# A grouped convolution and two attention layers on eight cores: loads issued behind taps, the norm shift on GpSimd, six fillers for eight, another order in the first two tiles, and the convolution's bias added to x by GpSimd

**Profiler page.** One profiled execution on the slowest core, in us unless ns is written; L12 is line 12 of the kernel. 1 busy time (PEld: TensorE's weight loads), 2 busy tenths in 40 slices (PEclk: granted clock), 3 DMA queues, 4 the chain that ended last, 5 costly groups with the idle time before them and its releaser, 6 DMA issues.

```text
span 243.8 us, 8182 instructions; the slowest of 8 cores (239.4 to 243.8 us)
## 1 busy us (share of the span) xinstructions
PE 221.6 (91%) x3538; PEld 132.0 (54%) x3538; DVE 198.9 (82%) x429; ACT 141.2 (58%) x233; POOL 153.2 (63%) x145
## 2 busy tenths in 40 slices
PE   0779999999998997999999869999997999999995
PEld 0337774444445574665656546566654556576563
DVE  1776485972997799899989999998998789798964
ACT  2122003037505495979779576977957597885930
POOL 9111004431614668887778688877868789788891
PEclk9999889988988999999999999999997999999999
DMA  6954615000400000000000000000001001010012
GB/s 146 293 178 129 170 30 191 0 0 8 167 0 3 0 7 0 3 5 0 3 3 3 3 0 3 4 4 3 3 0 46 33 15 43 3 46 29 21 46 86
DMA packets 5507, 10.50 MB, mean 43 GB/s; under 512 B 736, under 2 KB 3040, under 8 KB 5472
## 3 DMA queue, kind: packets, MB, share of 16 engines
q1 hardware_dynamic: 5472, 9.98, 13.6%
HBM read 7.88 MB, written 2.10 MB: 41 GB/s over the span
## 4 chain that ended last, share of the span: by engine, by line
PE 76%; DVE 5%; ACT 5%; POOL 5%; issue 4%; DMA 3%; SPq 1%; ACTq 0%; POOLq 0%; DVEq 0%
PE pair L292 21%; PE pair L280 12%; PE pair L237 9%; PE pair L334 9%; PE pair L324 7%; PE pair L306 7%; PE pair L250 6%; PE pair L257 4%; DMA XR<-xr 3%; ACT C L451 3%; POOL RA L826 2%; DVE KT L656 1%; POOL RA L831 1%; ACT XN L391 1%; POOL KZ L838 1%
## 5 line engine op out<-in xcount | busy, mean ns | idle before, releaser
L451 ACT ACTIVATE C<-pair 32x512 f32<-32x512 f32 x62 | 41.9, 675 | 36.9 <-PE pair L306 36.4
L292 PE MATMUL pair<-wq_sb,XN 128*128 128x512 f32 x128 | 60.9, 620 | 0.0
L826 POOL TENSOR_TENSOR RA<-RA,RB 128x512 f32<-128x512 f32 x32 | 40.7, 1279 | 20.6 <-DVE RB L629 20.4
L441 ACT ACTIVATE V<-VT 32x512 f32<-32x512 f32 x64 | 40.2, 629 | 7.3 <-DVE VT L648 6.3
L831 POOL TENSOR_TENSOR RA<-RA,peak 128x512 f32<-128x512 f32 x32 | 33.9, 1062 | 9.9 <-DVE peak L637 9.9
L292 PEld LDWEIGHTS pair<-wq_sb,XN 128*128 128x128 f32 x128 | 23.8, 195 | 26.8 <-issue 25.3
L391 ACT ACTIVATE XN<-X,norm 128x256 f32<-128x256 f32 (+1 forms) x36 | 21.8, 659 | 27.9 <-DVE norm L515 27.9
L280 PE MATMUL pair<-wq_sb,XN 128*32 128x256 f32 x512 | 33.8, 408 | 4.1 <-ACT XN L391 4.1
L627 DVE TENSOR_TENSOR RA<-pair,rope_sb 128x512 f32<-128x512 f32 x32 | 21.8, 681 | 11.5 <-PE pair L292 9.1
L334 PE MATMUL pair<-o_sb,wl_sb 128*128 128x256 f32 x120 | 29.9, 392 | 0.0
L257 PE MATMUL pair<-ones 128*128 128x512 f32 x42 | 22.0, 675 | 7.7 <-DMA XR<-xr 7.7
(11 more groups left out here) (68 smaller groups left out, 301.6 us busy)
## 6 DMA issues: line engine op xcount, KB each, us to landing
XR<-xr SPq DMA_DIRECT2D x8, 306.0 KB, 8.1
X<-x SPq DMA_DIRECT2D x4, 512.0 KB, 6.0
y<-lin_sb SPq DMA_DIRECT2D x7, 256.0 KB, 2.3
wq_sb<-wq SPq DMA_DIRECT2D x2, 768.0 KB, 5.5
w_sb<-w SPq DMA_DIRECT2D x1, 640.0 KB, 8.8
wl_sb<-wl SPq DMA_DIRECT2D x2, 256.0 KB, 5.9
w_sb<-w SPq DMA_DIRECT2D x1, 256.0 KB, 2.9
rope_sb<-rope SPq DMA_DIRECT2D x1, 256.0 KB, 6.0
```

Source lines behind the costliest of these rows:

```text
L292: last = pe.matmul(pairs[0][:, u * BANK:(u + 1) * BANK], XN[t.batch][:, k, t.j * C + u * P:t.j * C + (u + 1) * P], wq_sb[:, t.layer, k, C: ...
L441: last = act.activation(V4[rows, tb], VT[t.t % 2][rows], ACT.Copy)
L451: last = act.activation(C4[rows, cg, :, 0:D].rearrange("p a e b -> p a b e"), CT[rows, :].rearrange("p (s b e) -> p b s e", s=S, b=TB), AC ...
L826: pool.tensor_tensor(ra, ra, RB[w][t.t % 2][:], ALU.add).then_inc(add_done[w], 1)
```

**Old kernel.**

| | before |
|---|---|
| time, median of 2 runs | 246.82 us (246.05 to 247.59) |
| the profiled execution's own time | 245.9 us |
| its span on the slowest core (core 1) | 243.8 us |
| spans of the eight cores | 239.4 to 243.8 us |
| mean granted TensorE clock, cores 0 to 3 and 4 to 7 (medians) | 0.967 and 0.987 |
| busy: TensorE, VectorE, GpSimd, ScalarE | 91%, 82%, 63%, 58% |

**Task.**

```python
def _L0_conv_ref(x, W, b):            # 8 groups, 3x3, pad 1
    out = lax.conv_general_dilated(x, kernel, window_strides=(1, 1), padding=[(1, 1), (1, 1)], feature_group_count=8, ...)
    out = out + b.reshape(-1)[None, :, None, None]
    out = out.reshape(B, G, gout, L).transpose(0, 1, 3, 2)
    return out.reshape(B, G * gout, Ho, Wo)

def _L1_conv_ref(x, weight, bias):
    return jnp.einsum('oi,nihw->nohw', weight, x) + bias[:, 0][None, :, None, None]

def _L2_conv_ref(x, w_qkv, w_lin, b_lin, n_heads):      # _L3_conv_ref is the same
    xt = jnp.transpose(x.reshape(b, c, n), (0, 2, 1))
    q, k, v = jnp.split((xt @ w_qkv.T).reshape(b, n, n_heads, 3 * d_head), 3, axis=-1)
    q = jax.nn.softmax(_rope(q), axis=-1) * scale
    k = jax.nn.softmax(_rope(k), axis=-2)               # -2 is the axis of the heads
    context = jnp.einsum('bnhd,bnhe->bnde', k, v)
    o = jnp.einsum('bnhd,bnde->bnhe', q, context)
    o = jnp.transpose(o, (0, 1, 3, 2)).reshape(b, c, hh, ww)
    return jnp.einsum('bchw,oc->bohw', o, w_lin[:, :, 0, 0]) + b_lin[None, :, None, None]

x = x + _L0_conv_ref(_gn(x), L0_conv_W, L0_conv_b)
x = x + _L1_conv_ref(_gn(x), L1_conv_weight, L1_conv_bias)
x = x + _L2_conv_ref(_gn(x), L2_conv_w_qkv, L2_conv_w_lin, L2_conv_b_lin, 16)
x = x + _L3_conv_ref(_gn(x), L3_conv_w_qkv, L3_conv_w_lin, L3_conv_b_lin, 16)
```

**Change tried.**

- The tap of ones goes. `b0` holds the convolution's bias in the order in which the output is read, and GpSimd adds it to each half of x (`add_bias`) once it has landed and before the convolution's output is added.
- The loads of x, of the pointwise weights and of the first attention weights are issued one by one, each after a given tap (`after_tap`), and the query, key and value weights in two halves.
- VectorE negates the group means; GpSimd multiplies them by the inverse root (the norm's shift), which VectorE did.
- GpSimd adds batch 1's second half after the four pointwise sums of batch 0.
- Six fillers stand before the first tile in place of eight.
- The order in the first two tiles changes on TensorE, VectorE and GpSimd.

```diff
--- before.py
+++ after.py
...
@@ -82,7 +82,8 @@
         rope_sb = sb("rope_sb", [P, 2, TOK4, U, 2, D])
         b1_sb = sb("b1_sb", [P, CH])
         bl_sb = sb("bl_sb", [P, 2, CH])
-        w0_sb = sb("w0_sb", [P, PIECES, TAPS + 1, CG])
+        w0_sb = sb("w0_sb", [P, PIECES, TAPS, CG])
+        b0_sb = sb("b0_sb", [P, CH, CG])
         ones = sb("ones", [P, BANK])
         w1_sb = sb("w1_sb", [P, CH, C])
         wq_sb = sb("wq_sb", [P, 2, CH, 3 * C])
...
@@ -181,9 +185,11 @@
 
         @block.sync
         def _(sp):
-            def load_x(b):
-                for m in range(CH):
-                    sp.dma_start(X[:, b, m, :], x[b, m * P:(m + 1) * P, :]).then_inc(x_loaded[b][m], 16)
+            def load_x(b, m):
+                sp.dma_start(X[:, b, m, :], x[b, m * P:(m + 1) * P, :]).then_inc(x_loaded[b][m], 16)
+
+            def after_tap(b, tap):
+                sp.wait_ge(taps_done, b * TAPS + tap + 1)
 
             def load_pieces(b):
                 for q in range(PIECES):
@@ -193,14 +199,23 @@
             sp.dma_start(w0_sb[:], w0).then_inc(w0_loaded, 16)
             load_pieces(1)
             sp.wait_ge(x_norm_ready, 1)
-            load_x(0)
-            sp.wait_ge(taps_done, 1)
+            sp.dma_start(b0_sb[:], b0).then_inc(b0_loaded, 16)
+            load_x(0, 0)
+            after_tap(0, 1)
+            load_x(0, 1)
+            after_tap(0, 4)
             sp.dma_start(w1_sb[:], w1).then_inc(w1_loaded, 16)
             sp.dma_start(b1_sb[:], b1).then_inc(w1_loaded, 16)
-            load_x(1)
-            sp.wait_ge(taps_done, 2)
-            sp.dma_start(wq_sb[:, A], wq[:, A]).then_inc(attn_loaded[A], 16)
+            after_tap(0, 6)
+            load_x(1, 0)
+            after_tap(0, 8)
+            load_x(1, 1)
+            for m in range(CH):
+                after_tap(1, 2 + 2 * m)
+                sp.dma_start(wq_sb[:, A, m], wq[:, A, m]).then_inc(attn_loaded[A], 16)
+            after_tap(1, 6)
             sp.dma_start(rope_sb[:], rope).then_inc(attn_loaded[A], 16)
+            after_tap(1, 8)
             sp.dma_start(wl_sb[:, A], wl[:, A]).then_inc(attn_loaded[A], 16)
             sp.dma_start(bl_sb[:], bl).then_inc(attn_loaded[A], 16)
             sp.wait_ge(kv_done, 1)
@@ -226,19 +241,17 @@
                 pe.wait_ge(x_normed_act, (b + 1) * 2)
                 pe.wait_ge(x_normed_dve, (b + 1) * 2)
                 pe.wait_ge(w0_loaded, 16)
-                for tap in range(TAPS + 1):
+                for tap in range(TAPS):
                     kh, kw = divmod(tap, K)
                     for q in range(PIECES):
                         m, c = divmod(q, 2)
                         for g in range(GH):
                             r = quadrant(g, q)
                             rows = slice(r * CG, (r + 1) * CG)
-                            image = XR[b][rows, q, kh:kh + ROWS, kw:kw + WW] if tap < TAPS else ones[rows, :]
+                            image = XR[b][rows, q, kh:kh + ROWS, kw:kw + WW]
                             last = pe.matmul(CV[b][m][g * CG:(g + 1) * CG, c * BANK:(c + 1) * BANK], w0_sb[rows, q, tap, :],
-                                             image, start=tap == 0, stop=tap == TAPS, tile_position=(r * CG, g * CG))
-                    if tap == 4:
-                        last.then_inc(taps_done, 1)
-                last.then_inc(conv_done, 1)
+                                             image, start=tap == 0, stop=tap == TAPS - 1, tile_position=(r * CG, g * CG))
+                    last.then_inc(taps_done, 1)
 
             def pointwise(b):
                 for m in range(CH):
@@ -264,7 +277,7 @@
             pe.wait_ge(w1_loaded, 32)
             pointwise(0)
             pe.wait_ge(ts_done[1], B)
-            keep_clock(8)
+            keep_clock(6)
 
             def q(t):
 
@@ -335,7 +348,7 @@
                                          o_sb[t.t % 2][:, :, u, :], start=u == 0, stop=u == U - 1)
                 last.then_inc(lin_done, 1)
 
-            pe.wait_ge(attn_loaded[A], 16 * 4)
+            pe.wait_ge(attn_loaded[A], 16 * 5)
             first, second, third = TILES[0:3]
             kv(first)
             q(first)
@@ -343,8 +356,8 @@
             kv(second)
             context(first)
             q(second)
+            kv(third)
             attend(first)
-            kv(third)
             q(third)
             pe.wait_ge(attn_loaded[Bs], 16 * 2)
             for t in TILES[1:]:
...
@@ -506,11 +519,9 @@
                 last.then_inc(mv_done, 1)
                 dve.wait_ge(mv_done, e + 1)
                 dve.tensor_scalar(group_ve[:, e], group_mv[:, e, 1], GN_EPS, None, ALU.add).then_inc(ve_done, 1)
+                dve.tensor_scalar(group_neg[:, e], group_mv[:, e, 0], -1.0, None, ALU.mult).then_inc(neg_done, 1)
 
             def gn_end(e):
-                dve.wait_ge(rstd_done, e + 1)
-                dve.scalar_tensor_tensor(out=group_norm[:, e, 1], in0=group_mv[:, e, 0], scalar=-1.0, in1=group_norm[:, e, 0],
-                                         op0=ALU.mult, op1=ALU.mult).then_inc(shift_done, 1)
                 dve.wait_ge(shift_done, e + 1)
                 dve.transpose(norm[:, e], group_norm[:, e].unsqueeze(3).to_broadcast([P, 2, TB, 8])).then_inc(norm_ready, 1)
 
...
@@ -566,14 +575,14 @@
 
                 if b:
                     dve.wait_ge(res_done, m + 1)
-                dve.wait_ge(conv_done, b + 1)
+                dve.wait_ge(taps_done, (b + 1) * TAPS)
                 dve.transpose(TS[:, m, :].rearrange("p (w o) -> p w o", w=WW),
                               CV[b][m][:].rearrange("p (h w) -> p w h", h=HH)).then_inc(ts_done[m], 1)
 
             def add_traded(b, m):
 
                 dve.wait_ge(ts_done[m], b + 1)
-                dve.wait_ge(x_loaded[b][m], 16)
+                dve.wait_ge(b0_done, b * CH + m + 1)
                 dve.tensor_tensor(X[:, b, m, :], X[:, b, m, :], TS[:, m, :], ALU.add).then_inc(res_done, 1)
 
             def conv0_stats(b, m):
...
@@ -719,36 +728,41 @@
             pointwise_sum(1, 3)
             transpose_k(first)
             transpose_q(first)
+            rotate(second, KEY)
             pointwise_stats(1, 2)
-            rotate(second, KEY)
+            transpose_v(second)
+            peaks(second, KEY)
+            rotate(second, Q)
             pointwise_stats(1, 3)
-            rotate(second, Q)
-            transpose_v(second)
-            for t in TILES:
+            sums(second)
+            peaks(second, Q)
+            transpose_k(second)
+            transpose_o(first)
+            for t in TILES[1:]:
                 n1, n2, pp = tile(t.t + 1), tile(t.t + 2), tile(t.t - 2)
                 if n1:
-                    if t.t:
-                        rotate(n1, KEY)
-                        if late_input(n2):
-                            gn_end(EV[A, n2.batch])
-                        rotate(n1, Q)
-                        transpose_v(n1)
+                    rotate(n1, KEY)
+                    if late_input(n2):
+                        gn_end(EV[A, n2.batch])
+                    rotate(n1, Q)
+                    transpose_v(n1)
                     peaks(n1, KEY)
-                if t.t:
-                    transpose_q(t)
-                if t.t == 1:
-                    gn_fold(EV["conv1", 1])
+                transpose_q(t)
                 if t.t == LAST:
                     spread_last()
                 if n1:
                     peaks(n1, Q)
                     sums(n1)
+                if t.t == 1:
+                    gn_fold(EV["conv1", 1])
+                    transpose_k(n1)
+                    transpose_o(t)
+                    gn_end(EV["conv1", 1])
+                    continue
                 if t.t < LAST:
                     transpose_o(t)
                 if pp and pp.layer == A:
                     statistics(pp)
-                if t.t == 1:
-                    gn_end(EV["conv1", 1])
                 if n1:
                     transpose_k(n1)
                 if ends(pp):
@@ -791,23 +805,40 @@
             def x_gn(b):
                 pool.wait_ge(x_ve_done, b + 1)
                 pool.tensor_tensor(x_group_norm[:, b, 0], x_group_ve[:, b], mhalf[:], ALU.pow).then_inc(x_rstd_done, 1)
+                pool.wait_ge(x_rstd_done, b + 1)
+                pool.wait_ge(x_neg_done, b + 1)
+                pool.tensor_tensor(x_group_norm[:, b, 1], x_group_neg[:, b], x_group_norm[:, b, 0], ALU.mult).then_inc(x_shift_done, 1)
 
             def gn(e):
                 pool.wait_ge(ve_done, e + 1)
                 pool.tensor_tensor(group_norm[:, e, 0], group_ve[:, e], mhalf[:], ALU.pow).then_inc(rstd_done, 1)
+                pool.wait_ge(rstd_done, e + 1)
+                pool.wait_ge(neg_done, e + 1)
+                pool.tensor_tensor(group_norm[:, e, 1], group_neg[:, e], group_norm[:, e, 0], ALU.mult).then_inc(shift_done, 1)
 
             def add_traded(b, m):
 
                 pool.wait_ge(ts_done[m], b + 1)
```

(56 more changed lines are left out.)

**Predicted.** TensorE was taken to set the time from 16 us to 76 us. Gains of 1.15 + 2.1 + 2.5 = 5.7 us gave 241.1 us; half a microsecond off for GpSimd made it 241.6 us, range 239.6 to 244.6 us.

**After the run.** The edit cost 0.73% of the run time.

| | before | changed |
|---|---|---|
| time, median | 246.23 us (33 runs) | 248.09 us (34 runs) |
| ratio to before, 95% interval | | 1.0073 (1.0046 to 1.0099) |
| profiled execution's own time; span of its slowest core | 245.9; 243.8 us | 246.75; 244.8 us |
| busy: TensorE, VectorE, GpSimd | 91%, 82%, 63% | 89%, 83%, 67% |

The changed kernel is 0.7% slower; 2.1% faster was forecast. On another chip, side by side again, the ratio was 1.0126.

A forecast was written before the change was run, and what follows sets the result against it.

The forecast's parts named there:

- They fit into its idle time; half a microsecond off.: GpSimd's four bias adds, about 9.3 us, were to fit its idle time; half a microsecond was taken off for them.
- The forecast's own worry: The last bias add stands ahead of batch 0's norm; if its load, asked for at about 26 us, lands late, the norm waits.
- The rest of the sum: The gains forecast apart from the GpSimd allowance: 1.15 + 2.1 + 2.5 = 5.7 us, giving 241.1 us.
- The way to slower: Late x pieces and bias adds hold batch 0's norm 3 to 4 us, VectorE's order the first tiles likewise; near 248 us.
- The tap, 1.15 us: Convolution without the ones tap: 1.15 us less per batch, only batch 0's counting, as pointwise matmuls wait for its normalized input.
- Two fillers fewer, 2.1 us: Before the first tile, eight fillers at 1.05 us each become six, saving 2.1 us, with the next input ready just in time.
- The new order, 2.5 us: First two tiles: TensorE's stops of 0.85 us (context) and 1.61 us (turned keys) should both go, saving 2.5 us.

**Why the prediction was wrong.**

**The main cause.** The change is slower because GpSimd's four adds of the convolution's bias to x run beside VectorE operations that cannot go on meanwhile. In the changed kernel VectorE's normalization of a piece took up to 2.57 us instead of 0.57, its two adds to x took 5.43 us instead of 2.31, batch 0's norm came at 40.60 us instead of 37.23, and TensorE stood still for 3.03 us ahead of the pointwise matmuls, where on the slowest core of before it had not stopped at all (on cores 4 to 7 it had waited 0.7 to 1.4 us). With the same bias adds issued at other moments (batch 0's behind VectorE's normalization, batch 1's behind GpSimd's part of batch 0's norm) the ratio to the kernel before was 0.996, though TensorE still paused for 2.25 us there: batch 0's norm came at 37.48 us, and the first key matmuls began at 54.24 us instead of 57.37. With neither the tap of ones nor bias adds the ratio was 0.991; with the tap back and no bias adds, 0.998; with the bias adds as changed, 1.007 and, on another chip, 1.013; with the bias adds as the only change, 1.022.

What blocks is a class of operation, as the trace shows it: a scalar-operand pass from SBUF to SBUF (0.57 to 2.57 us), an add of two SBUF tensors (1.2 to 3.4 us), and, with the bias adds as the only change, even a product of four elements (0.16 to 2.33 us). Transposes kept their times beside the bias adds (2.36 us for two, 2.38 without). Beside a GpSimd add of the same size, in the kernel before, a piece of the statistics took 0.69 us and an add with one input in PSUM 0.73 us, as they do elsewhere (0.69 and 0.75). The Trainium skill has a rule for this in "SBUF — State Buffer", section "Who interferes with whom": VectorE shares a pair of SBUF ports with GpSimd, an instruction with two SBUF inputs or in a two-port mode contends for it, and whoever comes first has it for the whole instruction. The trace agrees: VectorE's operations begin while a bias add of 2.36 us is under way and end 0.32 us (a normalization, 0.57 us alone) to 1.1 us (an add, 1.2 us alone) after the recorded end of it, so that nearly all of their own work falls behind it.

**"They fit into its idle time; half a microsecond off."** This step failed. The forecast said that the bias adds fit into GpSimd's idle time and took off half a microsecond for them. It counted GpSimd's 9.3 us against GpSimd's own empty slots, and the work itself was about that (9.4 us where nothing stood in its way). It did not ask what VectorE does in those slots: the normalization of batch 1, then the adds to x, both on the path to the norm. The price was not 0.5 us but 4.0 to 5.3 us, by ratios to the kernel before (1.007 and 1.013 as changed, against 0.991 with neither tap nor adds, on different chips). The forecast's own worry, a last bias add that lands late and holds the norm on GpSimd, did not come true: GpSimd stood idle for 5.01 us before its part of batch 0's norm. A hint stood in the trace of before, where a shift of four elements took 1.01 us beside a GpSimd multiplication and 0.16 us elsewhere:

```profile
37.03 0.16 DVE L512 SCALAR_TENSOR_TENSOR group_norm<-group_mv,group_norm 128x4 f32<-128x4 f32 x1 [1.12 <-POOL group_norm L797]
...
93.15 1.06 POOL L838 TENSOR_TENSOR KZ<-E,rtotal 128x512 f32<-128x512 f32 x1
93.20 1.01 DVE L512 SCALAR_TENSOR_TENSOR group_norm<-group_mv,group_norm 128x4 f32<-128x4 f32 x1 [0.17 <-POOL group_norm L797]
```

The forecast read it as a cost that the change removes, not as a rule that its new adds would fall under.

**The rest of the sum.** It fell short as well. With neither tap nor bias adds the kernel gained 0.9% (0.991, 0.987 to 0.996), 2.2 us, where the forecast's 1.15 us for the tap, 2.1 for the fillers and 2.5 for the order make 5.7 us. The three terms are taken one by one below.

**The way to slower.** The forecast named late pieces of x and the bias adds, holding batch 0's norm by 3 to 4 us, and a new VectorE order that holds the first tiles by as much, to end near 248 us. The norm did come 3.37 us later, but VectorE was held and not the loads, and the order cost nothing; that the time came out at 248.09 us is luck. In the run with the bias adds as the only change, the two cores where x landed later, so that batch 1's bias adds started behind VectorE's first add, were the fast ones (240.3 and 240.6 us, the others 242.5 to 246.8).

**The clock.** The forecast had no term for it. Behind the 3.03 us pause the granted clock was 0.50, the 1.2 GHz level, and the pointwise matmuls took 8.81 us instead of 7.21. The Trainium skill says in "TensorE: Matmul & The Clock Gate", section "What's actually happening", that an idle array falls to 1.2 GHz; the rows agree. Not every pause brought it: on core 2 of the same execution the clock stayed at 1.00 behind 2.64 us. About as much came back: from 48 to 61 us the granted clock was 1.00 where it had been 0.81 before. Where the kernel before had run at a mean clock of 0.98 to 1.00, there was little to come back, which may be why the bias adds as the only change cost more on that chip (1.022); that was not tested.

**The tap, 1.15 us.** About right where nothing is paid for it: leaving out the bias altogether gained 0.8 us over keeping the tap by medians and 1.7 by ratios (0.991 against 0.998, intervals that overlap). The forecast said that the pointwise matmuls already waited for batch 0's input. On the slowest core they did not: half of the input was there at about 38.8 us and TensorE came free at 39.06 us. The conclusion, that only one of the two taps counts, holds with so small a distance. In the changed kernel the gain was lost, since VectorE, held in the normalization, turned batch 0's output at 27.62 us where it had at 27.44.

**Two fillers fewer, 2.1 us.** The trace comes near the 2.1 us, but for another reason. From the first filler to the first key matmul took 8.36 us before and 6.46 after, 1.9 us less. But the fillers of before ran at a granted clock of 0.81, 1.05 us each, and those of after at full clock. At full clock, in the run with the bias adds as the only change, eight took 7.03 us and the same stretch 6.87 us. So 1.5 us of the 1.9 are the clock's, and the two fillers are worth 0.4 us, with TensorE waiting 1.14 us behind the six for its input. The forecast had the input ready with little to spare; it was ready 6.0 us behind the first filler before and is ready 6.3 us behind it now, since GpSimd's last add of batch 1 and the shift stand ahead of it, so that six fillers at full clock end first.

**The new order, 2.5 us.** The stops of 0.85 and 1.61 us, ahead of the first attention matmul and of a later context matmul, did go, and the order alone still gave a ratio of 1.000 (0.998 to 1.002). Two stops came in: 1.10 us for GpSimd's division of the first tile's output, and 1.48 us for ScalarE's pass over the first linear result. That pass stands in ScalarE's list behind the input of a later tile, for which ScalarE stood idle for 3.12 us until batch 1's norm was ready, and the new order ends that norm behind the turns of keys and output. So the forecast struck two waits off the list and did not look for the next ones in line.

Still open: with the tap back, pauses of 0.3 to 1.5 us, with nothing that the profile shows behind them, stood inside batch 1's convolution on every core; the profiled run of the kernel before shows none there. The new times of the loads do not bring them by themselves: with the same times and the bias adds moved, five of eight cores had no such pause, and with the old times and the new order alone two cores had one, of 0.34 and 0.35 us. The cause stays open.

**What to carry to other kernels.**

Before work goes to an idle GpSimd, look at what VectorE does at that moment: an operation with two SBUF inputs, or a scalar-operand pass from SBUF to SBUF, that starts during a GpSimd tensor operation waits for its end; place the work beside transposes, statistics or PSUM reads instead, by an explicit wait if need be. A wait struck from the chain is worth only the distance to the next wait on the same engine, so list what else gates the same matmuls. The price of a filler depends on the clock it runs at and ends where its input is ready.

**What the runs showed of the hardware.**

- VectorE's operations of the blocked class do not slow in proportion: two normalizations begun at 23.38 us beside two bias adds ended 0.32 us after them, 4.32 us for 1.06 us of work.
- It goes both ways: where VectorE's adds came first, with the bias adds as the only change, GpSimd's two bias adds took 5.67 us instead of 4.71.
- GpSimd's product of four elements takes 0.20 us, its power of four elements 1.01 us; the shift on GpSimd costs about what VectorE's did (0.16 us). On GpSimd it stands ahead of the bias adds, where VectorE's product, with the bias adds as the only change, fell beside them and took 2.33 us.
